# Three state products moved from POOL to DVE, bias additions moved to earlier steps, and two tanh results kept in PSUM

## What was changed

Three units (44, 48 and 60) leave `POOL_C`, so DVE multiplies them by `c_rep`. POOL's four additions of `out_b` move from steps 53, 54, 59, 60 to 31, 32, 35, 36. ACT writes the tanh of `h` into the banks of the products YN0 and YN1, and that of `u` into those of U0 to U3, where it went to `pre` and to `u2`; these banks become free with DVE's silu, where they became free with the styling and with the convolution. Some waits move with it from ACT to DVE, and several steps shift by one or two.

```diff
-YS_AT, YM_AT, HS_AT = 0, 2, (9, 11)
+YS_AT, YM_AT, HS_AT = 0, 1, (9, 10)
-ZS_AT = (52, 53, 11, 12)
+ZS_AT = (52, 53, 13, 14)
-EXP_AT = (3, 16, 19, 22, 36, 39, 46, 48)
+EXP_AT = (4, 16, 19, 22, 36, 39, 46, 48)
-XR_AT, XZ_AT, AFFINE_AT = 24, (29, 30, 33, 36), (55, 56)
+XR_AT, XZ_AT, AFFINE_AT = 24, (31, 32, 33, 36), (55, 56)
-THZ_AT = (51, 52, 11, 12)
+THZ_AT = (51, 52, 13, 14)
-ADD_AT = (53, 54, 59, 60)
+ADD_AT = (31, 32, 35, 36)
-POOL_C = (0, 1, 4, 8, 12, 16, 17, 18, 20, 21, 24, 25, 28, 29, 30, 32, 33, 34, 36, 40, 44, 48, 52, 60)
+POOL_C = (0, 1, 4, 8, 12, 16, 17, 18, 20, 21, 24, 25, 28, 29, 30, 32, 33, 34, 36, 40, 52)
...
                 if half == 1:
-                    ins.then_inc(products.taken_sem(f"{name}{c}"), 1)
+                    ins.then_inc(modulated if name == "YN" else products.taken_sem(f"{name}{c}"), 1)
...
-            def tanh_h(products, c):
-                products.taken(act, f"YN{c}")
-                nc.scalar.activation(pre[:, c], hh[:, c], ACT.Tanh, scale=0.5).then_inc(thh_ready, 1)
+            def tanh_h(j, products, c):
+                act.wait_ge(modulated, j * DC + (c + 1))
+                nc.scalar.activation(products.bank(f"YN{c}")[:], hh[:, c], ACT.Tanh, scale=0.5).then_inc(thh_ready, 1)
...
-                nc.scalar.activation(u2[:, m], pre[:, m % 2], ACT.Tanh, scale=0.5).then_inc(thu_ready, 1)
+                act.wait_ge(convolved, j * IC + (m + 1))
+                nc.scalar.activation(products.bank(f"U{m}")[:], pre[:, m % 2], ACT.Tanh, scale=0.5).then_inc(thu_ready, 1)
...
-                v.scalar_tensor_tensor(out=hh[:, c], in0=pre[:, c], scalar=1.0, in1=hh[:, c], op0=ALU.add, op1=ALU.mult).then_inc(hs_ready, 1)
+                v.scalar_tensor_tensor(out=hh[:, c], in0=products.bank(f"YN{c}"), scalar=1.0, in1=hh[:, c], op0=ALU.add, op1=ALU.mult).then_inc(products.taken_sem(f"YN{c}"), 1)
...
-                ins.then_inc(products.taken_sem(f"U{m}"), 1)
+                ins.then_inc(convolved, 1)
...
-                v.scalar_tensor_tensor(out=u2[:, m], in0=u2[:, m], scalar=1.0, in1=pre[:, m % 2], op0=ALU.add, op1=ALU.mult).then_inc(u_ready, 1)
+                v.scalar_tensor_tensor(out=u2[:, m], in0=products.bank(f"U{m}"), scalar=1.0, in1=pre[:, m % 2], op0=ALU.add, op1=ALU.mult).then_inc(products.taken_sem(f"U{m}"), 1)
```

## The computation

```python
# layer 0
q, k, v = (layer_norm(x) @ w + b for each)
y = softmax(q k^T) v                               # 16 heads
h = layer_norm(y, sb_norm_w, sb_norm_b) * (1.0 + scale) + shift
x = x + silu(h) @ out_w + out_b
# layer 1
xn = layernorm(x, ln_g, ln_b) * (1.0 + scale) + shift
x_in, z = split(xn @ in_proj_w.T, 2)
u = silu(causal_conv(x_in, conv_w, 4 taps) + conv_b)   # 512 channels
dt_r, B, C = split(u @ x_proj_w.T, [64, 80])
dt = softplus(dt_r @ dt_proj_w.T + dt_proj_b)
def step(h, (dt_t, B_t, C_t, u_t)):                # 64 steps, 16 states a channel
    dA = exp(dt_t[:, :, None] * A)
    h = h * dA + (dt_t * u_t)[:, :, None] * B_t[:, None, :]
    y = einsum('bdn,bn->bd', h, C_t)
y = (ys + u * D_param) * silu(z)
out = x + gate * (y @ out_proj_w.T)
```

## Baseline

| | before |
|---|---|
| median of 3 runs | 2704.07 us (2698.49 to 2714.2) |
| the profiled execution | 2702.68 us, span 2700.9 us |
| busy: DVE, POOL, PE, ACT | 2417.3 us (89%), 2221.0 us (82%), 1989.1 us (74%), 1627.8 us (60%) |
| chain that ended last | POOL 46%, issue 27%, DVE 12%, PE 8%, ACT 4% |
| `bu` products, POOL L446 | x1024, 1526.3 us, 1504 ns each |
| scans, DVE L895 | x1024, 1229.0 us, 1210 ns each |
| state products, DVE L904 | x640, 551.6 us, 864 ns each |
| state products, POOL L454 | x384, 512.7 us, 1335 ns each |

### Its profile

How to read it: one execution, slowest core, us unless ns; L and a number is a source line. 1 busy time by engine, 2 the same in 40 slices (tenths; PEclk the granted TensorE clock), 3 DMA queues, 4 the chain that set the end, 5 groups by cost and what they waited for, 6 DMA issues and landing times.

```text
span 2700.9 us, 38422 instructions
## 1 busy us (share of the span) xinstructions
PE 1989.1 (74%) x10696; PEld 931.1 (34%) x10696; DVE 2417.3 (89%) x3261; ACT 1627.8 (60%) x2901; POOL 2221.0 (82%) x1572
## 2 busy tenths in 40 slices
PE   5788777777877777787778877777787778776543
PEld 3443233343434334343333434333343423322111
DVE  2448999999999999999999999999999999999987
ACT  2457666756656665666666566666666666665532
POOL 0018898989889898988989898898989889899997
PEclk9798898898878889887887878788887988867765
DMA  4033224433332443333344333334424233434330
GB/s 126 26 96 78 65 69 102 102 92 83 90 73 69 102 102 87 85 86 75 74 102 102 74 98 77 75 84 102 102 71 101 72 77 78 102 94 94 94 86 8
DMA packets 166905, 227.86 MB, mean 84 GB/s; under 512 B 31089, under 2 KB 83217, under 8 KB 166738
## 3 DMA queue, kind: packets, MB, share of 16 engines
q1 hardware_dynamic: 163186, 222.43, 34.4%
q10 hardware_dynamic: 3552, 3.84, 0.4%
HBM read 175.24 MB, written 50.99 MB: 84 GB/s over the span
## 4 chain that ended last, share of the span: by engine, by line
POOL 46%; issue 27%; DVE 12%; PE 8%; ACT 4%; DMA 1%; SPq 1%; POOLq 1%; DVEq 0%; ACTq 0%
POOL bu L446 34%; POOL hp L454 9%; DVE hp L895 5%; DVE hp L904 2%; POOL xt L435 2%; PE front L1029 2%; POOL gate L467 1%; PE acc L1138 1%; ACT z L517 1%; DVE stats L804 1%; DVE pre L868 1%; PE front L1057 1%; PE front L1061 1%; DMA rep<-staged 1%; POOL stage L460 1%
## 5 line engine op out<-in xcount | busy, mean ns | idle before, releaser
L446 POOL TENSOR_TENSOR bu<-rep,b_rep 128x512 f32<-128x512 f32 x1024 | 1526.3, 1504 | 280.3 <-DVE hp L895 259.9
L895 DVE TENSOR_TENSOR_SCAN hp<-da,bu 128x512 f32<-128x512 f32 x1024 | 1229.0, 1210 | 110.0 <-ACT da L628 76.2
L628 ACT ACTIVATE da<-rep,a_col 128x504 f32<-128x504 f32 x1024 | 702.2, 688 | 423.4 <-DVE hp L895 404.7
L1138 PE MATMUL acc<-hp,sel_red 128*32 128x512 f32 x2048 | 355.1, 773 | 372.0 <-DVE hp L904 340.6
L904 DVE TENSOR_TENSOR hp<-hp,c_rep 128x512 f32<-128x512 f32 x640 | 551.6, 864 | 0.0
L454 POOL TENSOR_TENSOR hp<-hp,c_rep 128x512 f32<-128x512 f32 x384 | 512.7, 1335 | 0.0
L1029 PE MATMUL front<-xm,w_in 128*128 128x512 f32 x512 | 295.0, 707 | 55.7 <-ACT stage L529 26.7
L1138 PEld LDWEIGHTS acc<-hp,sel_red 128*32 128x32 f32 x2048 | 45.4, 121 | 568.6 <-issue 349.3
L460 POOL TENSOR_TENSOR stage<-stage,u 128x512 f32<-128x512 f32 x64 | 102.5, 1602 | 147.5 <-DVE stage L888 147.5
L1123 PE MATMUL front<-xd,sel_bc 96*128 96x512 f32 x256 | 154.7, 727 | 25.7 <-DVE prob L835 16.0
L1029 PEld LDWEIGHTS front<-xm,w_in 128*128 128x128 f32 x512 | 101.7, 220 | 206.7 <-issue 105.9
(11 more groups left out here) (110 smaller groups left out, 2888.9 us busy)
## 6 DMA issues: line engine op xcount, KB each, us to landing
rep<-staged SPq DMA_DIRECT2D x512, 256.0 KB, 6.3
staged<-stage SPq DMA_DIRECT2D x64, 512.0 KB, 4.3
xz<-in_x SPq DMA_DIRECT2D x16, 512.0 KB
xt<-in_x SPq DMA_DIRECT2D x16, 512.0 KB, 8.2
gate<-gate_rows SPq DMA_DIRECT2D x32, 256.0 KB, 4.0
x_rows<-xt SPq DMA_DIRECT2D x16, 512.0 KB, 4.8
x_keep<-x_rows SPq DMA_DIRECT2D x16, 512.0 KB, 4.5
out_x<-gate SPq DMA_DIRECT2D x16, 512.0 KB, 3.2
```

What stands on the lines that cost most here:

```text
L446: nc.gpsimd.tensor_tensor(bu[:, k % BU_RING], rep4[:, c % 2, 1, q], b_rep[:, g], ALU.mult).then_inc(bu_ready, 1)
L628: nc.scalar.activation(seqs(da[k % 2][:])[:, :, 1:T], seqs(rep4[:, c % 2, 0, q])[:, :, 1:T], ACT.Exp, scale=a_col[:, u:u + 1]).then_inc(da ...
L895: v.tensor_tensor_scan(hp[:, k % HP_RING], da[k % 2][:], bu[:, k % BU_RING], 0.0, ALU.mult, ALU.add).then_inc(scanned, 1)
L1138: ins = t.matmul(acc[SD * q:SD * q + SD], sel_red[:], hp[:, (n * QD + q) % HP_RING], start=False, stop=(n % NG == NG - 1), tile_position=( ...
```

## A guess before measuring

DVE, near full everywhere, and POOL, full only in the last third, share the burden. Gains of 3 and 2 us less a 2 us stall, on 16 tiles, give about 40 us less: 2664 us, range 2620 to 2705.

## Timing with the edit

The edit cost 6.5% of the run time.

The changed kernel takes 2881.76 us, against 2708.4 us for the kernel before on the same chip: a ratio of 1.0645, 95% interval 1.0613 to 1.0676. It is slower by 173 us, or 11 us on each of 16 tiles; the kernel before was timed once more beside it, so its median, 2708.4 us, is now of four runs.

What follows compares the result with a forecast made beforehand.

Steps and rivals of the forecast that it cites:

- would stall about 2 us a tile: At scan 12: Z2's product waits for the second silu of h, delaying the sum of states behind it; about 2 us.
- POOL's relief: In the last third of a tile: POOL loses 8.7 us of work, DVE gains 2.6; about 3 us of time.
- The fewer collisions: DVE and POOL wait less on a shared way into SBUF, partly repaying the 2.6 us DVE gains in the last third.
- sentence on the other side: Whole tile: DVE, not POOL, sets the pace, adding some 3.5 us a tile; chance of slower 0.09.
- 2755 us: Time forecast for the whole kernel if DVE sets the pace everywhere, some 3.5 us more a tile.
- 1.7 and 2 us: Per tile, if DVE sets the pace: 1.7 us more work on DVE and a stall of 2 us or more.
- counted the additions within the last third: Four POOL additions of 1182 ns, 4.7 us, move out of the full last third into a stretch with room.
- The cheaper silus: Six silu operations a tile read their tanh from PSUM: 6 x 0.15 = 0.9 us less on DVE.
- the expected 2 us a tile: Time expected from the six silus: 0.9 us less on DVE and six fewer collisions for POOL.
- the 0.4 us for each collision spared on POOL: At the six silus of a tile: each collision POOL avoids saves it perhaps 0.4 us.

## Looking back

### Why the prediction was wrong

It forecast 2664 us, faster; the kernel takes 2881.76 us, 1.0645 of before (1.0613 to 1.0676). The main cause is that PSUM banks are freed later. A tile has 64 scans on DVE; ACT, POOL and PE feed them. PE's products (Z2, XD and so on) go through a ring of three PSUM banks, which pass from product to product in a fixed order, and the kernel puts PE's matmuls in that same order, so a product waiting for its bank stops all that stands behind it, sums of states included, and the scans wait for those sums. With both tanhs put back into SBUF and their banks freed early, all else as changed, the kernel took 2687.91 us, 194 us less. With both tanhs in SBUF but the banks still freed only by the silus, it took 2860.55 us: the late release costs 173 us of the 194.

- **h's banks were seen, but mis-sized.** The prediction held that the product Z2 would wait for the second silu of h, and that scan 12, which needs the sum of states queued behind Z2 and Z3, would stall about 2 us a tile. The chain was right and the wait is 5.58 us. It left out how slowly PE works after waiting. In the trace before, the four matmuls of Z3 take 1.98 us at a granted clock of 1.00 of full, the 2.4 GHz level. After the change PE is idle 6.45 us, does the two matmuls of C3, and then does the eight of Z2 and Z3 in 6.63 us, where two times 1.98 would be 3.96. That is 2.7 of the 5.6 us; without it the wait would be 2.9 us, an estimate from these figures and near the forecast. Nor did it look past scan 12: scans 12 to 16 lose another 2 us. With the tanh of h alone put back and its banks freed early, the changed kernel fell by 143 us to 2739.19 us. With Z2 and Z3 issued behind that sum instead of ahead of it, and every late release kept, it fell by 92 us to 2789.27 us and scan 12 waited for nothing: the stall is made by what stands behind the blocked product.

Z3 in the kernel before (a timeline cut at 1332 us shows of it one matmul of 0.70 us), and busy time by stretch around it; each row gives the stretch, its us, the busy us of PE, PEld, DVE, ACT and POOL, and ends with the granted clock, the DMA share and GB/s:

```profile
1331.95 1.98 PE L1029 MATMUL front<-xm,w_in 128*128 128x512 f32 x4 [0.73 <-ACT probT L541]
...
1331.00:1335.00 4.00, 3.27 (x14) 0.98 (x14) 4.00 (x5) 3.69 (x7) 4.00 (x3) 1.00 0.01 2
```

and in the changed kernel the idle stretch, C3, Z2 and Z3, and last the stretch of U2:

```profile
1246.00:1252.00 6.00, 0.00 (x0) 0.00 (x0) 5.37 (x6) 6.00 (x16) 6.00 (x5) 0.92 0.00 0
1252.00:1255.00 3.00, 2.08 (x2) 0.50 (x2) 3.00 (x4) 0.67 (x3) 3.00 (x3) 0.50 0.01 3
1255.00:1262.00 7.00, 6.69 (x12) 2.65 (x16) 2.07 (x3) 2.48 (x5) 2.42 (x2) 0.55 0.00 0
...
1314.00:1322.00 8.00, 8.00 (x26) 3.76 (x27) 5.83 (x10) 1.35 (x2) 5.84 (x6) 0.50 0.06 10
```

The clock is at its lower level, 1.2 GHz (0.50), right after PE's idle stretch, and the stretch of Z2 and Z3 still averages 0.55. The Trainium skill, page "TensorE: Matmul & The Clock Gate", section "What's actually happening", puts it as "the default state is throttled, and activity releases the throttle"; the trace agrees, with 0.50 after 6 us without a matmul and 1.00 where PE had been at work.

- **U's banks were left out.** The prediction weighed the held banks of YN0 and YN1 and never asked the same of U0 to U3, although the diff makes both changes. The product U2 waits for the silu of u0 (ACT then waits 4.43 us for U2), and XD for the silu of u2. The lower clock is here too: U2's four matmuls take 3.78 us, at 0.50. With the tanh of u alone put back and its banks freed early, the changed kernel fell by 100 us to 2781.92 us. Beside the kernel with both tanhs in SBUF and no late release, h's tanhs and late banks cost 94 us, U's 51, and both 194.

- **POOL's relief was priced where DVE sets the pace.** The prediction took POOL's full last third, 19.66 of 20 us, as the limit there and expected 3 us a tile from moving work out of it. DVE's 19.75 of 20 stood in the same row. With the tanhs in SBUF and POOL relieved, scans 44 to 64 take 47.19 us (46.81 before), though in one tile's last third, 41.80 us long for 42.10, POOL is busy 35.01 us for 41.71 and DVE 41.49 for 41.79. Three state products moved alone make the kernel 11 us slower (2717.43 us, 1.0039, interval 1.0027 to 1.0051). The fewer collisions that the prediction counted on did come: in that kernel a state product takes DVE 798 ns on average for 853, and DVE is busy 2423.3 us in all for 2417.3 with 48 products more. The prediction's sentence on the other side, that DVE sets the pace everywhere, was right for this stretch; its 2755 us counted 2 us a tile for the stall and nothing for U's banks (and its own terms, 1.7 and 2 us on 16 tiles, give 2763).

- **The additions and shifted steps are worth about 30 us**, the difference between 2717.43 us (only the state products moved) and 2687.91 us (all of the change but the tanhs in PSUM and the late release). Additions and steps were not run apart. The prediction had counted the additions within the last third, where nothing came back. By the scans' starts the gain sits at scans 0 to 10 (21.62 us a tile against 22.69) and 28 to 32 (13.66 against 14.66), not where the additions left.

- **The cheaper silus came, but no gain from them shows.** Their durations fell as forecast, silu_u from 818 to 669 ns and silu_h from 909 to 668. The Trainium skill, page "SBUF — State Buffer", section "Who interferes with whom", says that a DVE instruction with two SBUF inputs contends with a GpSimd instruction that reads SBUF, and one with at most one SBUF input, outside the two-port modes, does not; the trace agrees, 669 and 668 ns being close to the 667 of silu_z, which always had a PSUM input. But the kernel with late banks and tanhs in SBUF is 21 us faster than the one with tanhs in PSUM, so the expected 2 us a tile do not show in the time, though waits moved with the tanhs and their place was not run alone. Of these 2 us only 0.9 came from durations in the trace; the 0.4 us for each collision spared on POOL was given without a row, though the trace shows one of that size: POOL's state product beside the first silu of h takes 1.76 us before and 1.27 after.

### What to carry to other kernels

A product's own PSUM bank is not free scratch space: keeping a result there lengthens the time for which the bank is taken, and with a fixed ring and a fixed order of PE's products the delay can be passed to everything queued behind the bank's next user. Before such a change, walk the ring for every product whose release moves, and compare the new release not with when the next user's result is wanted but with when the next instruction in PE's queue is wanted; price the products behind it at the lower clock if PE will have been idle. When two engines are both near full in a stretch, relieving one need not give anything: here 6.7 us less of POOL's work shortened the stretch by 0.3 us. If the release can't be moved, moving the urgent work ahead of the blocked product in PE's order can give much of it back, 92 of 173 us here.

### What the runs showed that was not expected

- A wait on PE costs more than itself. The eight matmuls of Z2 and Z3 take 6.63 us when a wait of 0.93 us stands between C3 and them, and 4.51 us in the kernel where the sum of states runs in that gap; both kernels have about 6.5 us of idle PE before C3.
- The two groups of late banks cost 94 and 51 us alone but 194 together; 49 us come only from the pair. The largest part lies between scans 28 and 32, and which waits make it is open.
- POOL's additions (128x256) take 1182 ns at their old steps, where they ran beside DVE's state products in the tile looked at, and 723 at the new ones, beside its scans and convolution steps. None of it reached the time of the stretch that they left.
- In these traces a collision of DVE and POOL is paid by the one that starts second, so one engine's mean hides it. The 909 ns of silu_h before are a first silu of 0.66 us and a second of about 1.16. The first starts just before POOL's state product, and it is POOL that takes longer. In the kernel before:

```profile
1331.70 1.76 POOL L454 TENSOR_TENSOR hp<-hp,c_rep 128x512 f32<-128x512 f32 x1
...
1336.28 1.15 DVE L853 SCALAR_TENSOR_TENSOR stage<-pre,stage 128x512 f32<-128x512 f32 x1
```

and in the changed kernel, where silu_h reads its tanh from PSUM (with the changed steps and the tanh in SBUF this product takes 1.76 us again):

```profile
1251.62 1.27 POOL L454 TENSOR_TENSOR hp<-hp,c_rep 128x512 f32<-128x512 f32 x1
```

With the tanhs back in SBUF at the new steps, silu_h takes 1209 ns on average: its second silu now starts earlier in one of POOL's `bu` products and takes 1.75 us.
